# Attention with a mixture of adapters on eight cores: new order of the first loads, and new steps for the loop

**Profiler page.** One profiled execution on the slowest core, in us unless ns is written; L12 is line 12 of the kernel. 1 busy time (PEld: TensorE's weight loads), 2 busy tenths in 40 slices (PEclk: granted clock), 3 DMA queues, 4 the chain that ended last, 5 costly groups with the idle time before them and its releaser, 6 DMA issues.

```text
span 376.8 us, 5909 instructions; the slowest of 8 cores (372.6 to 376.8 us)
## 1 busy us (share of the span) xinstructions
PE 347.0 (92%) x2113; PEld 309.7 (82%) x2113; DVE 267.0 (71%) x579; ACT 188.4 (50%) x372; POOL 197.2 (52%) x136
## 2 busy tenths in 40 slices
PE   0665999879999999999999999999999999999996
PEld 0564998769898989889988989898989898887875
DVE  3597278875877687868687797678785878775762
ACT  3554334642563654564454455455636535654450
POOL 0634556744375735763574529653657357640650
PEclk9997799978999999999999999999999999999999
DMA  6952103030111203140302130231222031342011
GB/s 190 309 186 83 57 2 102 12 143 24 50 64 56 85 2 112 30 167 1 113 28 69 44 114 2 74 121 33 80 57 83 3 112 36 107 112 83 1 56 56
DMA packets 12844, 28.84 MB, mean 77 GB/s; under 512 B 1552, under 2 KB 1808, under 8 KB 12816
## 3 DMA queue, kind: packets, MB, share of 16 engines
q1 hardware_dynamic: 12816, 28.47, 23.1%
HBM read 27.94 MB, written 0.52 MB: 76 GB/s over the span
## 4 chain that ended last, share of the span: by engine, by line
PE 81%; DVE 11%; DMA 2%; ACT 2%; issue 2%; SPq 1%; POOL 0%; DVEq 0%; ACTq 0%
PE ring L1010 34%; PE attended L1010 13%; PE summed_out L1010 12%; PE scores L1010 12%; PE ring L1096 9%; DVE crossed L819 2%; DMA prob<-in_x 2%; DVE prob L853 1%; DVE prob L845 1%; DVE rot L816 1%; DVE stats L908 1%; ACT prob L672 1%; ACT prob L697 1%; DVE xnT L785 1%; DVE probT L859 1%
## 5 line engine op out<-in xcount | busy, mean ns | idle before, releaser
L697 ACT ACTIVATE prob<-prob,row_max 128x128 f32<-128x128 f32 (+3 forms) x64 | 49.7, 778 | 80.6 <-DVE row_max L845 80.6
L859 DVE TENSOR_TENSOR probT<-ring,probT 128x512 fp32r<-128x512 f32 (+1 forms) x80 | 49.9, 633 | 23.7 <-ACT probT L610 23.7
L1010 PE MATMUL scores<-kT,qT 128*128 128x512 f32 (+4 forms) x288 | 63.2, 351 | 0.3 <-DVE row_max L845 0.3
L1010 PE MATMUL attended<-probT,v 128*128 128x512 f32 (+3 forms) x288 | 62.0, 352 | 1.3 <-DVE probT L859 1.1
L528 POOL TENSOR_TENSOR wo_parts<-wo_raw,wo_parts 128x512 fp32r<-128x512 f32 x28 | 39.8, 1421 | 41.3 <-ACT wo_parts L610 41.3
L610 ACT ACTIVATE probT<-ring 128x512 fp32r<-128x512 f32 (+1 forms) x80 | 43.6, 552 | 34.0 <-PE ring L1096 31.1
L557 POOL TENSOR_TENSOR rot<-rot,crossed 128x512 f32<-128x512 f32 x31 | 40.0, 1291 | 35.2 <-DVE crossed L819 35.2
L1010 PEld LDWEIGHTS attended<-probT,v 128*128 128x128 f32 x288 | 47.9, 191 | 9.6 <-DVE probT L859 2.4
L1010 PEld LDWEIGHTS ring<-wv_parts,xnT 128*128 128x128 f32 x384 | 50.0, 197 | 3.0 <-DVE crossed L819 1.9
L1010 PE MATMUL ring<-wv_parts,xnT 128*128 128x256 f32 x384 | 50.7, 290 | 1.6 <-DVE crossed L819 1.6
L1010 PEld LDWEIGHTS scores<-kT,qT 128*128 128x128 f32 x288 | 47.3, 192 | 5.0 <-issue 0.5
(11 more groups left out here) (101 smaller groups left out, 407.9 us busy)
## 6 DMA issues: line engine op xcount, KB each, us to landing
wq_raw<-in_wq SPq DMA_DIRECT2D x14, 512.0 KB, 3.6
wo_raw<-in_wo SPq DMA_DIRECT2D x28, 256.0 KB, 2.7
prob<-in_x SPq DMA_DIRECT2D x4, 512.0 KB, 9.9
wk_raw<-in_wk SPq DMA_DIRECT2D x8, 256.0 KB, 4.0
wv_raw<-in_wv SPq DMA_DIRECT2D x4, 512.0 KB, 4.2
cos_sin<-in_tables SPq DMA_DIRECT2D x2, 512.0 KB, 11.2
wq_raw<-in_wbase SPq DMA_DIRECT2D x2, 512.0 KB, 4.1
wq_raw<-in_wo SPq DMA_DIRECT2D x2, 512.0 KB, 3.4
```

The lines of the kernel that those rows point to most:

```text
L697: act.activation(prob_row(t), prob_row(t), ACT.Exp, bias=row_max[:, t:t + 1], scale=-1.0, accum_out=row_sum[:, t:t + 1]).then_inc(exp_done, 1)
L859: dve.tensor_tensor(probT[:, c % PARTS, LO, 0:n], bank("pt", c)[:, 0:n], probT[:, c % PARTS, HI, 0:n].bitcast(f32), ALU.subtract)\
L1010: mm = pe.matmul(to, lhs[a], rhs[b], start=first and n == 0, stop=last and n == 2)
```

**Starting point.**

| what | before |
|---|---|
| median of 3 runs | 378.77 us (377.96 to 395.08) |
| the profiled execution | 378.9 us, span 376.8 us on core 5 |
| spans of the 8 cores | 372.6 to 376.8 us |
| PE busy | 347.0 us, 92% of the span |
| DVE, POOL, ACT busy | 267.0, 197.2, 188.4 us |
| chain that ended last | PE 81%, DVE 11%, DMA 2%, ACT 2% |
| read from memory | 27.94 MB, 76 GB/s over the span |

**Task.**

```python
xn = layernorm(x)                              # x: (2, 1024, 512), float32
q, k, v = xn @ Wq + bq, xn @ Wk + bk, xn @ Wv + bv   # 32 query heads, 8 key groups, D = 128
q, k = rope(q), rope(k)
scores = einsum('bgrsd,bgtd->bgrst', q, k) / sqrt(D), causal
attn = softmax(scores) @ v  ->  @ Wo + bo
base = xn @ W_base.T + b_base
weights = normalized(relu(softmax(xn @ W_gate.T) - sigmoid(xn @ W_thr.T + b_thr) / 8))
moe = einsum('ner,ne,eor->no', xn @ A.T, weights, B) * 2
out = x + attn + base + moe
```

**Patch.** The first loads go out from a list, `FIRST_LOADS`, in a new order. The second query weights, `wq[1]`, are no longer held in the buffer of the values' weights but in the later half of the key tables `cos_sin`, whose own load therefore waits for `wq_lo` 2; the loads of `wv[0]` and `wk[1]` lose the waits that the sharing had asked for. The crossed terms of unit 1 go to a free part of `prob` instead of `wk_raw`. All tables of steps have new numbers.

```diff
-SCORE_AT = (0, 0, 2, 3, 6, 8, 14, 18)
-PROJ_AT = (2, 7, 12, 17)
-V_AT = (5, 16)
-TURN_AT = (13, 14, 16, 21, 22, 24, 24, 26, 30, 30)
-ATTEND_AT = (19, 19, 19, 25, 25, 27, 30, 30, 31, 32)
-OUT_AT = (36, 39, 42, 42)
-
-MAX_AT = (1, 1, 2, 2, 7, 11, 14, 18)
-NORM_AT = (3, 3, 6, 7, 9, 15, 15, 19)
-CROSS_AT = (2, 10, 14, 18)
-V_LOW_AT = (6, 18)
-P_LOW_AT = (14, 14, 15, 21, 24, 24, 25, 28, 32, 33)
-CTX_LOW_AT = (22, 35)
-
-EXP_AT = (3, 3, 3, 3, 7, 10, 15, 18)
-V_HIGH_AT = (4, 15)
-P_HIGH_AT = (14, 14, 16, 19, 21, 23, 23, 27, 30, 32)
-CTX_HIGH_AT = (19, 32)
-ROT_HIGH_AT = (9, 14, 16, 25)
-WO_HIGH_AT = (18, 21, 38, 40)
-WQ_HIGH_AT = (6, 13)
-WK_HIGH_AT = (21,)
-WV_HIGH_AT = (17,)
-
-ROTATE_AT = (1, 5, 10, 22)
-ROT_LOW_AT = (2, 10, 13, 23)
-WO_LOW_AT = (20, 23, 36, 36)
-WQ_LOW_AT = (1, 9)
+SCORE_AT = (0, 0, 3, 3, 5, 7, 11, 17)
+PROJ_AT = (1, 6, 8, 19)
+V_AT = (4, 13)
+TURN_AT = (10, 11, 17, 21, 23, 24, 24, 26, 29, 30)
+ATTEND_AT = (19, 19, 22, 24, 24, 28, 29, 30, 30, 31)
+OUT_AT = (34, 42, 43, 44)
+
+MAX_AT = (0, 0, 3, 3, 5, 10, 14, 15)
+NORM_AT = (1, 4, 5, 5, 11, 15, 15, 21)
+CROSS_AT = (2, 10, 12, 22)
+V_LOW_AT = (5, 18)
+P_LOW_AT = (14, 14, 20, 22, 23, 24, 25, 27, 32, 33)
+CTX_LOW_AT = (23, 35)
+
+EXP_AT = (1, 6, 6, 6, 8, 14, 15, 17)
+V_HIGH_AT = (7, 15)
+P_HIGH_AT = (14, 14, 16, 17, 20, 21, 28, 28, 31, 33)
+CTX_HIGH_AT = (17, 33)
+ROT_HIGH_AT = (8, 11, 15, 27)
+WO_HIGH_AT = (27, 36, 36, 40)
+WQ_HIGH_AT = (6, 12)
+WK_HIGH_AT = (18,)
+WV_HIGH_AT = (15,)
+
+ROTATE_AT = (0, 2, 8, 17)
+ROT_LOW_AT = (3, 13, 16, 21)
+WO_LOW_AT = (22, 29, 33, 39)
+WQ_LOW_AT = (1, 4)
 WK_LOW_AT = (22,)
-WV_LOW_AT = (17,)
-
-LOAD_WQ_AT = (2, 8)
-LOAD_WK_AT = (13,)
-LOAD_WV_AT = (15,)
+WV_LOW_AT = (20,)
+
+LOAD_WQ_AT = (5, 7)
+LOAD_WK_AT = (15,)
+LOAD_WV_AT = (19,)
 LOAD_RESIDUAL_AT = 6
-LOAD_WO_AT = (15, 26, 26, 33)
-
-
-X_TURN_AT = (2, 2, 9, 9, 9, 9, 13, 13, 13, 16)
-FIRST_PROJ_AT = (4, 5, 10, 17)
-FIRST_V_AT = (16, 18)
-STATS_AT = (2, 2, 3, 4, 7, 7, 10, 10)
-X_LOW_AT = (3, 3, 10, 10, 10, 11, 13, 14, 14, 17)
-FIRST_CROSS_AT = (6, 11, 12, 17)
-FIRST_V_LOW_AT = (22, 22)
-X_NORM_AT = (5, 5, 7, 7, 12, 13, 13, 13)
-X_HIGH_AT = (2, 2, 10, 10, 10, 10, 14, 14, 14, 17)
-FIRST_HIGH_AT = (0, 2, 3, 10, 15, 23)
-FIRST_ROT_HIGH_AT = (10, 14, 16, 26)
-FIRST_V_HIGH_AT = (17, 17)
-VARIANCE_AT = (5, 12)
-FIRST_ROOT_AT = (5, 11)
-ROOT_AT = (5, 12)
-FIRST_LOW_AT = (2, 3, 6, 9, 15, 20)
-FIRST_ROTATE_AT = (7, 13, 13, 17)
+LOAD_WO_AT = (16, 16, 31, 34)
+
+
+X_TURN_AT = (2, 6, 7, 9, 9, 9, 14, 15, 15, 16)
+FIRST_PROJ_AT = (6, 9, 10, 20)
+FIRST_V_AT = (18, 24)
+STATS_AT = (2, 5, 5, 6, 8, 8, 10, 11)
+X_LOW_AT = (0, 1, 13, 13, 13, 15, 18, 18, 21, 22)
+FIRST_CROSS_AT = (9, 17, 20, 22)
+FIRST_V_LOW_AT = (22, 24)
+X_NORM_AT = (3, 3, 4, 4, 6, 7, 10, 13)
+X_HIGH_AT = (0, 1, 3, 4, 4, 5, 12, 13, 14, 19)
+FIRST_HIGH_AT = (1, 2, 3, 5, 20, 21)
+FIRST_ROT_HIGH_AT = (5, 14, 19, 24)
+FIRST_V_HIGH_AT = (19, 21)
+VARIANCE_AT = (6, 14)
+FIRST_ROOT_AT = (2, 6)
+ROOT_AT = (6, 16)
+FIRST_LOW_AT = (0, 4, 2, 6, 10, 13)
+FIRST_ROTATE_AT = (4, 8, 10, 21)
 MASK_TURN_AT = 3
 MASK_COPY_AT = 4
-FIRST_ROT_LOW_AT = (12, 13, 13, 18)
+FIRST_ROT_LOW_AT = (6, 9, 10, 21)
 
 GATE_AT = (2, 5)
@@ -185,6 +185,10 @@
 
 
 STAGES = (slice(0, QT), slice(QT, QT + TC), slice(QT + TC, XT))
+FIRST_LOADS = (("ident", 0), ("xq", 0), ("xq", 1), ("mask", 0), ("wq0", 1), ("wq0", 0), ("x", 0),
+               ("x", 1), ("wk", 0), ("x", 2), ("bias", 0), ("qtable", 0), ("wq", 1), ("x", 3),
+               ("wv", 0), ("bthr", 0), ("table", 0), ("wv", 1), ("wk", 1), ("wq", 2),
+               ("table", 1))
 FIRST_WEIGHTS = (("q", 0), ("k", 0), ("q", 1), ("v", 0), ("q", 2), ("k", 1))
 
 
@@ -395,10 +399,10 @@
             return (summed_out if t in (2, 3) or t >= 6 else scores)[:, t % 2, :]
 
         def crossed_row(u):
-            return wk_raw[:, :, :].rearrange("p k d -> p (k d)") if u == 1 else crossed[:, :]
+            return prob[:, ST * HID:] if u == 1 else crossed[:, :]
 
         def wq_row(n):
-            return wv_raw[:, :, :].rearrange("p k d -> p (k d)") if n == 1 else wq_raw[:, :]
+            return cos_sin[:, :, CH:2 * CH] if n == 1 else wq_raw[:, :]
 
         def v_part(w):
             pair, q = divmod(w, V_UNITS)
@@ -413,22 +417,19 @@
             k = 2 * (n - 2 * GROUPS) if n < LAST_WO else 0
             return wb_parts[:, :, k:k + 2, :].rearrange("p a k n -> p a (k n)")
 
+        def wq_halves(n):
+            return wq_part(1).rearrange("p a (b m) -> p a b m", b=2) if n == 1 else wq_part(n)
+
         block = ctx.enter_context(nc.Block())
 
         @block.sync
         def _(sp):
             def load_wq(n):
-                if n == 0:
-
-                    for at, done in ((0, wq0_in), (KT * D, wq_in)):
-                        sp.dma_start(wq_row(0)[:, at:at + KT * D], wq[0, :, at:at + KT * D])\
-                            .then_inc(done, 16)
+                if n == 1:
+                    sp.dma_start(wq_row(1), wq[1, :, :].rearrange("p (a m) -> p a m", a=2))\
+                        .then_inc(wq1_in, 16)
                     return
-                if n == 1:
-                    sp.dma_start(wq_row(1), wq[1, :, :]).then_inc(wq1_in, 16)
-                    return
-                if n:
-                    sp.wait_ge(wq_lo, n if n > 2 else 1)
+                sp.wait_ge(wq_lo, n if n > 2 else 1)
                 if n >= LAST_WO:
                     head = H - RH + 2 * (n - LAST_WO)
                     sp.dma_start(wq_raw[:, :].rearrange("p (r n) -> p r n", r=2),
@@ -441,16 +442,12 @@
             def load_wk(n):
                 if n:
                     sp.wait_ge(wk_lo, n)
-                if n == 1:
-                    sp.wait_ge(rotated, 2)
                 sp.dma_start(wk_raw[:, :, :], wk[n, :, :, :] if n < GROUPS else badapt)\
                     .then_inc(wk_in, 16)
 
             def load_wv(n):
                 if n:
                     sp.wait_ge(wv_lo, n)
-                else:
-                    sp.wait_ge(wq_lo, 2)
                 sp.dma_start(wv_raw[:, :, :], wv[n, :, :, :] if n < GROUPS // 2 else wgate)\
                     .then_inc(wv_in, 16)
 
@@ -469,29 +466,35 @@
                              rows(x[n * 2 * P:(n + 1) * 2 * P, :])).then_inc(x_in[n], 16)
 
             def load_table(n):
+                if n == 1:
+                    sp.wait_ge(wq_lo, 2)
                 sp.dma_start(cos_sin[:, :, n * CH:(n + 1) * CH], tables[:, :, n * CH:(n + 1) * CH])\
                     .then_inc(table_in[n], 16)
 
-            for t in range(QT):
-                sp.dma_start(wo_raw[:, t, :], xq[t * P:(t + 1) * P, :]).then_inc(xq_in[t], 16)
-            sp.dma_start(ident[:, :], masks[:, 2 * P:3 * P]).then_inc(ident_in, 16)
-            load_wq(0)
-            sp.dma_start(mask_in, masks[:, P:2 * P]).then_inc(mask_loaded, 16)
-            load_x(0)
-            load_x(1)
-            load_wk(0)
-            load_wq(1)
-            sp.dma_start(cos_sin_q[:, :, :], qtables).then_inc(qtable_in, 16)
-            sp.dma_start(bias[:, :], bqkv).then_inc(bias_in, 16)
-            load_table(0)
-            load_x(2)
-            load_x(3)
-            load_table(1)
-            sp.dma_start(bthr_wide[:, 0:1], bthr.partition_broadcast(P)).then_inc(bthr_in, 16)
-            load_wv(0)
-            load_wq(2)
-            load_wk(1)
-            load_wv(1)
+            def load_first(what, n):
+                if what == "xq":
+                    sp.dma_start(wo_raw[:, n, :], xq[n * P:(n + 1) * P, :]).then_inc(xq_in[n], 16)
+                elif what == "ident":
+                    sp.dma_start(ident[:, :], masks[:, 2 * P:3 * P]).then_inc(ident_in, 16)
+                elif what == "mask":
+                    sp.dma_start(mask_in, masks[:, P:2 * P]).then_inc(mask_loaded, 16)
+                elif what == "wq0":
+                    half = slice(n * KT * D, (n + 1) * KT * D)
+                    sp.dma_start(wq_row(0)[:, half], wq[0, :, half])\
+                        .then_inc((wq0_in, wq_in)[n], 16)
+                elif what == "qtable":
+                    sp.dma_start(cos_sin_q[:, :, :], qtables).then_inc(qtable_in, 16)
+                elif what == "bias":
+                    sp.dma_start(bias[:, :], bqkv).then_inc(bias_in, 16)
+                elif what == "bthr":
+                    sp.dma_start(bthr_wide[:, 0:1], bthr.partition_broadcast(P))\
+                        .then_inc(bthr_in, 16)
+                else:
+                    {"x": load_x, "table": load_table, "wk": load_wk, "wq": load_wq,
+                     "wv": load_wv}[what](n)
+
+            for what, n in FIRST_LOADS:
+                load_first(what, n)
             for g in range(GROUPS + 1):
                 for s in range(STEPS):
                     for n in of_heads(g, s, LOAD_WO_AT):
@@ -541,7 +544,7 @@
                                        wq_part(0)[:, HI, half].bitcast(f32), ALU.subtract)\
                         .then_inc(wq_lo, 1)
                     return
```

(10 more changed lines are left out.)

**Outcome.** Run time went down by 4.1%.

| what | before | after |
|---|---|---|
| median | 378.96 us | 363.46 us |
| ratio, 95% interval | | 0.9588 (0.9549 to 0.9628) |
| profiled execution, span of the slowest core | 378.9, 376.8 us | 363.4, 361.3 us |
| PE busy | 347.0 us, 92% | 338.5 us, 94% |
| DVE, POOL, ACT busy | 267.0, 197.2, 188.4 us | 275.5, 202.9, 189.4 us |

What follows compares the result with a forecast made beforehand. The prediction took TensorE to bound the kernel between its first and last stretch; 5.5 us won ahead of the loop and nothing for loop and tail gave 378.8 - 5.5 = 373.3 us, range 368.5 to 377.8 us.

Steps and rivals of the forecast that it cites:

- the loop was given nothing: Loop and tail: PE busy all 40 us from 120 to 160 us, so a new order wins nothing there.
- The head: Ahead of the loop, PE busy 5.80 us of ten from 30 to 40 us: of 6 us there, 5.5 us counted.
- The variances of the second half of the keys: Ahead of the loop: taken near 26 us instead of 30.33 us, behind one query rotation and ahead of the second.
- the first values' projection: Ahead of the loop, at 38.28 us before: starts 5 to 7 us earlier, and all TensorE work behind shifts with it.
- The keys' first projection: Ahead of the loop, at 27.56 us before: should start about 1 us earlier.
- The turned tiles: Second half of the keys, turned from 33.27 us before: no longer waited for when the keys' projection ends.
- The first query projection: Ahead of the loop, waited 3.67 us for the queries' low part: starts perhaps 1 us earlier, held by the weights' low part.
- The feared way to slower: Second key table loads late, loop's new steps open a 1 us wait a group: 387 us; slower by over 2% has chance 0.04.

**Why the prediction was wrong.**

The forecast was 373.3 us, within 2% of before; measured were 363.46 us, 4.1% less.

**The step that failed: the loop was given nothing.** The prediction read PE's 40.00 us of busy time in 40 us as "no idle time to win", and put loop and tail at nothing. The main cause of the measured outcome is the new order inside the loop: with the loop's new steps alone, and everything ahead of it as before, the kernel took 368.77 us (ratio 0.9733), 9.7 of the 15.5 us. On cores whose clock stayed up in both kernels, the time from the first scores to the end fell by 8.6 us (325.3 to 316.7 us). Within it, for both parts together:

- Each full group became 0.66 us shorter (40.13 to 39.46 us). TensorE had waited four times in a group, 0.13 to 0.23 us each, for VectorE to free a PSUM bank or to finish a normalized row, mostly where turned (transposed) chunks of probabilities followed each other closely. The new order puts other products between them. That these waits add up to the gain is worked out from the starts of the matmuls in one group (0.71 us); one of the places was tested. Putting a single product back, so that two turned chunks are neighbours again, brought a group to 40.04 us and the kernel to 366.8 us. In the trace these waits show neither in PE's busy share nor among its waits: the modelled end of a matmul, 0.27 us behind its start for a turn, covers them. They show as idle time of the weight loads (0.20 us at such a place), as a longer row of turns (1.17 against 1.03 us), and as fewer matmuls in the same time (253 against 256 to 259 in 40 us). The Trainium skill, page Perfetto Trace Analysis, section Identifying the Most-Contended Engine, says that the matmul busy share is no good measure of how near TensorE is to its limit, and to take the share of its peak arithmetic and the busy share of the weight loads instead. The trace agrees: their share was 35.86 us of 40 before and 36.22 us after, while PE stood at 40.00 in both; but the rise of 1.0% is less than the 1.7% by which a group became shorter.
- Group 0 became 4.6 us shorter, 0.8 us of it by the clock. The wait of 2.69 us was in the trace before as idle time of PE, but the prediction didn't count it. It stood in the chain from the last scores through maximum, exponentials and normalization, which began behind a projection on TensorE and a rotation on VectorE. Moving only those two behind the scores and the maximum took group 0 from 33.70 to 30.02 us on the slowest core, and from 32.9 to 30.0 us where the clock had stayed up before. Of the last 1.0 us down to 29.06 us, 0.6 us is a shorter wait of TensorE for VectorE ahead of the values' projection of the group (1.65 to 1.07 us); the rest was not taken apart.
- Group 1 became 2.4 us shorter, 1.8 us of it by the clock. On four of the eight cores in the profile before, the slowest among them, the granted clock fell to its lower level (1.2 GHz) behind that wait: a mean of 0.89 from 70 to 100 us on the slowest, and 41.94 us for the group, against 40.1 us on a core whose clock stayed up. With the new order of the loop, and with the old one less that wait, it was 1.00 there on all eight cores. With the old loop behind the new head the wait was there again on every core, but the clock fell on one only (0.89). So in these profiles the fall came only with the wait, but not always; what decides on which cores it comes stays open. The Trainium skill, page TensorE: Matmul & The Clock Gate, Part 1: The HAM clock gate, says that TensorE's clock is set by how busy it has been. The trace agrees in that every fall in this stretch came with the longest wait of the loop (2.7 us), though four cores of the profile before had the same wait and kept their clock.

**The head: right in direction and near in size, wrong in its parts.** It was to give 5.5 us. With the new part ahead of the loop alone the kernel took 372.13 us, 6.3 us less. Part of that is not the head's work: by the mean of the eight cores the first scores came 4.8 us earlier, and the rest goes with the clock in the loop, which fell on one core of its profile and not on four. The variances of the second half of the keys were expected near 26 us and came at 26.37 us. But the first values' projection was to start 5 to 7 us earlier and started 2.5 us earlier (38.28 to 35.81 us); another 2.0 us came from its run at full clock (3.11 us in place of 5.09 us), which the prediction had not counted. The keys' first projection was expected 1 us earlier and came 1.8 us later, at 29.38 us, because the second query projection ahead of it moved from 19.34 to 25.33 us, behind four turned tiles, and on this core ran partly at the lower clock (4.21 us). On the five cores where the clock stayed up, the keys' projection started at 26.4 to 27.3 us, where all eight cores before have 26.4 to 27.8 us, and the values' projection at 32.8 to 33.7 us, where before it was 37.1 to 38.4 us: by the means, 4.7 us earlier. The turned tiles, which were no longer to be waited for, still cost TensorE 1.07 and 0.56 us on the slowest core. The first query projection was to start 1 us earlier and started 0.5 us later (14.41 to 14.88 us), held by the weights' low part, as foreseen. And the prediction took the gain from the order of VectorE's work and from the inputs alone; with the new steps but the old buffers the kernel took 375.16 us, and on its slowest core ScalarE stood 4.66 us waiting for the values' weights ahead of the second square roots.

**The feared way to slower did not come.** The kernel was to become slower if the second key table came too late and the new steps of the loop opened a wait of 1 us a group. The table, loaded behind more waits, was issued at 32.66 us and its rotation ran at 41.96 us, right when the projection's product was there; and the groups became shorter, not longer.

**What to carry to other kernels.**

A TensorE that is shown wholly busy may still wait: compare the number of matmuls in equal stretches, look at the idle time of the weight loads, and measure from a fixed product of one round to that of the next. Put other products between two pieces of TensorE work that recycle the same few PSUM banks; in this kernel one such neighbourship cost 0.55 us of a 39.5 us group. A difference on the slowest core can hold a fall of the clock: compare cores at the same clock before a gain is given to the order of work. When steps are laid out anew, judge the whole set: the keys' projection moved by itself took 2.9 us out of group 0 at full clock and gave it back as 1.2 us in group 1 and 0.6 us in each group after it, and new steps gave their full gain only with the buffer that let their load go out early.

**What the runs showed of the hardware that was not expected.**

- A wait of 2.7 us of TensorE in the middle of dense work was followed on four of eight cores by a stretch at half clock. On the slowest (mean 0.89 over 30 us) 2.6 us were lost by it, 0.8 us in group 0 and 1.8 us in group 1, so the wait cost this core 5.3 us in all. With the same wait, the clock fell on one core with the new part ahead of the loop, on eight with its new steps alone and on six with its new loads alone; it fell on none of 32 in the four profiles without the wait.
- A wait of 0.13 to 0.23 us behind a turn leaves no idle time between the matmul rows; a row only gets longer (eight turns in 1.17 us in place of 1.03 us).
- A group's length repeats within 0.08 us from group to group and core to core at full clock (groups 2 to 6: 39.46 to 39.50 us after, 40.09 to 40.17 us before), so one profile tells differences of a tenth of a microsecond a group, which the times of whole runs don't resolve.
